# Layer 1's convolution as 64x64 quadrants, with layer 0's sums turned back by TensorE

## The edit

Layer 0 turns its sums to natural order before its Relu: banks 1 to 7 as soon as they have been copied to SO, bank 0 after the statistics, whose results stand in it. Scale and bias of the batch norm are turned by the same matrix with two matmuls of one column and copied to `natural`; the Relu then reads the banks of PSUM. Layer 1's input is so in natural order, and its convolution is built as layer 0's: each 128x128 block-diagonal matmul becomes two of 64x64, two banks are worked on at a time, and the banks come in the order 0, 2, 1, 3, 4, 6, 5, 7. The weights of conv2 are loaded and masked in natural order.

```diff
-                            block_weights(v, WC[i], ps9, "half_perm" if q else "half_nat")
+                            block_weights(v, WC[i], ps9, "half_nat")
...
-                BANKS = [0, 2, 1, 3, 4, 6, 5, 7] if layer == 0 else list(range(NBANK))
+                BANKS = [0, 2, 1, 3, 4, 6, 5, 7]
+                natural = sb("natural", [128, 2])
                 whole = [max(BANKS.index(2 * b), BANKS.index(2 * b + 1)) + 1 for b in range(NB)]
...
-                        if layer == 0:
-                            for n in range(0, NBANK, 2):
+                        for n in range(0, NBANK, 2):
+                            if quantiser:
                                 quantiser.pe_before(t, n)
                                 quantiser.pe_before(t, n + 1)
...
-                        else:
-                            for k in range(NBANK):
-                                for tap in range(TAPS):
-                                    mm = t.matmul(bank(k), WC[1][:, tap, :], patch(src, k, tap), start=(tap == 0),
-                                                  stop=(tap == TAPS - 1))
-                                mm.then_inc(c_ps, 1)
+                            for tap in range(TAPS):
+                                for i in range(2):
+                                    k = BANKS[n + i]
+                                    for h in range(HALVES):
+                                        r, o = 64 * h, 64 * (h ^ i)
+                                        mm = t.matmul(PS[o:o + 64, k, :], WC[layer][r:r + 64, tap, r:r + 64],
+                                                      patch(src, k, tap)[r:r + 64], start=(tap == 0),
+                                                      stop=(tap == TAPS - 1), skip_group_check=True)
+                            mm.then_inc(c_ps, 2)
...
+                        def to_natural(k):
+
+                            for h in range(HALVES):
+                                o = 64 * (h ^ (k // 2 % 2))
+                                mm = t.matmul(PS[o:o + 64, k, :], K["to_nat"][:, 64 * h:64 * h + 64],
+                                              SO[:, BANK * k:BANK * k + BANK], start=True, stop=True,
+                                              skip_group_check=True)
+                            mm.then_inc(nat_ps, 1)
+
+                        if not layer:
+                            for k in range(1, NBANK):
+                                t.wait_ge(s_sb, k + 1)
+                                to_natural(k)
                         gn.pe(t, 1, K["mean_pair"][:, :])
+                        t.wait_ge(normed, 1)
                         if layer:
-                            t.wait_ge(normed, 1)
                             for k in range(NBANK):
...
+                                to_natural(k)
+                        else:
+                            t.matmul(PS[:, 0, 128:129], K["to_nat"][:, :], gn.scale[:, 0:1], start=True, stop=True)
+                            t.matmul(PS[:, 0, 129:130], K["to_nat"][:, :], gn.bias[:, 0:1], start=True,
+                                     stop=True).then_inc(nat_ps, 1)
+                            t.wait_ge(border, 1)
+                            to_natural(0)
...
                         if not layer:
-                            a.wait_ge(normed, 1)
-                            for b in range(NB):
+                            a.wait_ge(nat_ps, NBANK)
+                            a.activation(natural[:, :], PS[:, 0, 128:130], ACT.Copy)
+                            a.drain().then_inc(border, 1)
+                            for b in (1, 2, 3, 0):
+                                if b == 0:
+                                    a.wait_ge(nat_ps, NBANK + 1)
                                 a.activation(P2[:, b, 1:H + 1, 1:W + 1],
-                                             SO[:, PX * b:PX * b + PX].rearrange("p (y x) -> p y x", y=H), ACT.Relu,
-                                             scale=gn.scale[:, 0:1], bias=gn.bias[:, 0:1])
+                                             PS[:, 2 * b:2 * b + 2, :].rearrange("p a (y x) -> p (a y) x", x=W),
+                                             ACT.Relu, scale=natural[:, 0:1], bias=natural[:, 1:2])
```

More of the change, by code:

```diff
@@ L632, in _ @@
                         for h in range(HALVES):
-                            if q == 2:
-                                load(RAW1[:, q, :, :].rearrange("o (j h i) t -> o j h (i t)", j=NJ, h=2)[:, :, h],
-                                     w.rearrange("o (j i) t -> o j (i t)", i=NI))
-                            else:
-                                load(RAW1[:, q, 64 * h:64 * h + 64, :], w)
+                            load(RAW1[:, q, 64 * h:64 * h + 64, :], w)
                     for i, name in enumerate(("bn1_g", "bn1_b", "bn2_g", "bn2_b")):
```

## What the kernel has to compute

```python
def _adder3x3(x, w):
    ...
    def per_co(wc):
        return -jnp.sum(jnp.abs(patches - wc), axis=-1)
    ...
out = _adder3x3(_conv3x3(x, conv1_w, stride=1), add1_w)
out = jax.nn.relu(_bn_train(out, bn1_g, bn1_b))
out = _adder3x3(_conv3x3(out, conv2_w, stride=1), add2_w)
out = _bn_train(out, bn2_g, bn2_b)
return jax.nn.relu(out + x)
```

## Where the time went without the edit

| what | value |
|---|---|
| time, median of 3 runs | 3935.15 us (3934.74 to 3935.42) |
| the profiled execution's own time | 3933.44 us |
| its span in the profile | 3931.6 us |
| PE, DVE, ACT, POOL busy | 3267.5, 3075.4, 2899.3, 906.8 us |
| span from 592.3 to 627.0 us: layer 0's convolution | PE busy 34.39 us |
| 640 to 1595 us: layer 0's loop over Z | PE 926.62, DVE 921.13, ACT 928.22 us busy |
| 1616.7 to 1681 us: layer 1's convolution | PE busy 64.30, DVE 15.12, ACT 4.27 us |
| 1694 to 2650 us: layer 1's loop over Z | PE 925.26, DVE 911.71, ACT 928.51 us busy |

### Its profile

The page is one execution under the profiler, slowest core; times in us unless marked ns, Lnnn a source line. Parts: engine busy times, 40 slices in busy tenths (PEclk is TensorE's granted clock), DMA queues, the critical chain, the costliest instruction groups (busy, mean ns, idle before and its releaser), DMA issues. The chain is left out here.

```text
span 3931.6 us, 58571 instructions
## 1 busy us (share of the span) xinstructions
PE 3267.5 (83%) x22186; PEld 1296.8 (33%) x22186; DVE 3075.4 (78%) x3332; ACT 2899.3 (74%) x2954; POOL 906.8 (23%) x974
## 2 busy tenths in 40 slices
PE   3777559999999999899999999997586786786666
PEld 2455333233333333333333334433132232232222
DVE  5888667999999999489999999983376666666555
ACT  1777325999999999399999999980365665656655
POOL 1100000000000000000000000000577777777775
PEclk8677669999999999999999999998797898888777
DMA  2200000000000000000000000000213123122211
GB/s 47 104 1 1 1 3 1 1 2 2 1 1 1 2 2 1 1 1 2 1 1 1 1 2 1 2 1 19 55 53 73 53 58 74 53 63 69 58 53 43
DMA packets 117620, 89.55 MB, mean 23 GB/s; under 512 B 96496, under 2 KB 98576, under 8 KB 117340
## 3 DMA queue, kind: packets, MB, share of 16 engines
q0 software_dynamic: 28672, 58.78, 5.3%
q1 hardware_dynamic: 87036, 26.30, 3.0%
q10 hardware_dynamic: 1632, 0.56, 0.1%
HBM read 65.60 MB, written 19.96 MB: 22 GB/s over the span
## 5 line engine op out<-in xcount | busy, mean ns | idle before, releaser
L1582 ACT ACTIVATE adder_layer_Z<-adder_layer_CP,AN 128x2048 f32 x984 | 1873.6, 2003 | 33.5 <-PE PS L1543 32.7
L1543 PE MATMUL PS<-adder_layer_Z,c_adder_out 128*32 128x512 f32 x16896 | 1844.5, 593 | 58.9 <-ACT adder_layer_Z L1582 32.2
L1628 DVE TENSOR_SCALAR adder_layer_Z<-adder_layer_CP,AW 128x2048 f32 x1128 | 1369.7, 1280 | 47.4 <-PE PS L1543 33.5
L1543 PEld LDWEIGHTS PS<-adder_layer_Z,c_adder_out 128*32 128x32 f32 x16896 | 648.7, 110 | 1254.3 <-issue 1173.6
L1999 POOL DMA_INDIRECT sampler_G<-neighbours,sampler_IDX x896 | 851.3, 950 | 372.7 <-issue 272.8
L2286 ACT ACTIVATE sampler_HY<-PS,G_hat 128x512 f32<-128x512 f32 x512 | 308.5, 685 | 274.7 <-PE PS L2165 212.3
L1635 DVE SCALAR_TENSOR_TENSOR adder_layer_Z<-adder_layer_CP,AW,adder_layer_Z 128x1024 f32<-128x1024 f32 x384 | 476.3, 1282 | 33.5 <-issue 33.5
L2058 DVE TENSOR_TENSOR sampler_G<-sampler_G,PS 128x1792 f32<-128x1792 f32 x64 | 129.3, 2021 | 157.2 <-DMA sampler_G<-neighbours,sampler_IDX 152.5
L2288 ACT ACTIVATE sampler_HY<-sampler_HY 128x2048 f32<-128x2048 f32 x128 | 244.5, 1910 | 9.0 <-issue 0.4
L1500 POOL MEMSET XP<- 128x4624 f32 x1 | 4.0, 3951 | 1046.8 <-PE PS L1559 1046.8
L1495 POOL MEMSET adder_layer_CP<- 128x4624 f32 x2 | 7.9, 3954 | 1020.2 <-POOLq L1490 1020.1
(11 more groups left out here) (380 smaller groups left out, 2816.3 us busy)
## 6 DMA issues: line engine op xcount, KB each, us to landing
sampler_G<-neighbours,sampler_IDX POOLq DMA_INDIRECT x896
neighbours<-top_k_zero SPq DMA_DIRECT2D x16, 578.0 KB, 7.3
neighbours<-sampler_HT SPq DMA_DIRECT2D x256, 32.0 KB, 1.7
X<-in_x SPq DMA_DIRECT2D x8, 256.0 KB, 6.4
out<-X SPq DMA_DIRECT2D x8, 256.0 KB, 3.1
P<-in_L_conv_conv_w SPq DMA_DIRECT2D x4, 144.0 KB
P<-in_L_conv_add_w SPq DMA_DIRECT2D x4, 144.0 KB
RAW<-in_L_conv_w SPq DMA_DIRECT2D x4, 144.0 KB
```

The lines of the kernel that those rows point to most:

```text
L1543: mm = t.matmul(PS[32 * j:32 * j + 32, k, :], K["adder_out"][:, 32 * i:32 * i + 32], Z[:, r % SLOTS, j, c:c + BANK], start=False, stop=Fal ...
L1582: op = a.activation(z(r, j), seen(ch, ty, tx), ACT.Relu, bias=ANf[:, weight(ty, tx, j, i)])
L1628: op = v.tensor_scalar(z(r, j), seen(ch, ty, taps[0]), AWf[:, weight(ty, taps[0], j, i)], 0.0, ALU.subtract, ALU.max)
```

## Expected

Layer 1's convolution stands alone on the path, and the loop after it, with PE, DVE and ACT near 97% busy, mostly cannot recover a later start. -30 + 2.6 + 1.5 + 5.5 = -20.4 us, giving 3914.7 us, range 3908 to 3922.

## On the chip

Run time went down by 0.67%.

The changed kernel takes 3909.12 us (median of 3 runs, 3907.68 to 3909.19) where the kernel before took 3935.15 us: a ratio of 0.9933, 95% interval 0.9915 to 0.9951, or 26.0 us less. Run again later beside other runs of the kernel before (3934.64 us), it took 3909.46 us, a ratio of 0.9936 (0.9919 to 0.9952), or 25.2 us less. The forecast of 3914.7 us is a ratio of 0.9948 and lies inside both intervals.

A forecast was written before the change was run, and what follows sets the result against it.

The forecast's parts named there:

- The convolution: Layer 1's convolution: as quadrants it takes 34.4 us, as in layer 0, instead of 64.2 us; about 30 us removed.
- Turning banks 1 to 7 ahead of the statistics' matmul: Layer 0 on PE: seven banks at 0.9 us each delay the statistics' matmul from 1607.6 to 1610.2 us; adds 2.6 us.
- Turning scale and bias: Layer 0, between statistics and Relu: two one-column matmuls, a copy to `natural` and its drain add 1.5 us together.
- DVE's late start by the third image's box sum: Before layer 1's loop: DVE begins Z some 6.5 us after the convolution, not 1.1; with the second copy, adds 5.5 us.
- The loop over Z itself, the later layers and layer 0's convolution stay as they are: Rest of the kernel: the loop over Z, the later layers and layer 0's convolution are unchanged; no term in the sum.
- The way to end slower, a worse rhythm of the loop: Layer 1's 956 us loop: ACT and DVE alternately wait for Z slots; 3% costs 29 us, about 3943 us; slower 0.02.

The follow-up runs named there:

- the kernel with one bank at a time: Changed kernel with layer 1's quadrant matmuls reordered: all nine taps of one bank, then of the other of the pair; 3929.70 us.
- the kernel with the turning alone: Changed kernel with layer 1's convolution back as full-array matmuls in the old bank order, leaving only the turning of layer 0's sums; 3933.59 us.

## Afterwards

### Why the prediction was right, and what it missed

The main cause of the gain is that layer 1's convolution runs on four quadrants of the array at once: from 64.1 to 33.6 us, 30.5 us less in both of two traces of each kernel. With the same 64x64 matmuls ordered so that mostly two quadrants work at a time it took 52.9 us, and the kernel 20.2 us more. The other engines had little to do in this stretch (before, DVE was busy for 15.1 and ACT for 4.3 of its 64.3 us) and waited for its end, so the gain was not hidden. Three prices of 9.2 us together came back: 2.8 us for turning layer 0's sums, 5.3 us for a later start of DVE on Z, and 1.1 us in the loop behind it. In these stages, from layer 0's last matmuls to the end of layer 1's first chunk, 21.3 us are gained, for a forecast of 20.4; measured were 26.0 and, repeated, 25.2 us. The mechanism was forecast rightly. That the sum of the stages comes so close owes something to luck, since one price was put 1.1 us too high and another 0.9 us too low; and the measured 3909.12 us lies near the fast end of the range of 3908 to 3922, for gains outside these stages, which the forecast did not have (see the last point but one).

- **The convolution, forecast at -30 us: right.** Layer 0 already ran it so, in 34 us, and its rows carried over. Of the Trainium skill, the page "TensorEngine Tiling (Array Packing)", section "Tiling Modes", says that 64x64 makes four tiles, which "operate independently"; this agrees with the trace of the kernel with one bank at a time, in which a step took 0.43 us with two or with four quadrants in it.
- **Turning banks 1 to 7 ahead of the statistics' matmul, forecast at +2.6 us: right.** It was 2.4 us. PE was turning until 1611.0 us while DVE had been ready since 1608.4.
- **Turning scale and bias, forecast at +1.5 us: too large.** It was 0.4 us net. The two small matmuls, the copy and its drain put 0.9 us more between the statistics and the Relu (1.21 us for 0.27); the estimate took each small matmul at the 0.6 us that it needs on a PE that has gone slow. But PE, having just turned seven banks, was still at a granted clock of 1.00 (2.4 GHz) between 1611 and 1615 us, and the statistics' two matmuls took 0.38 us each in place of 0.51 to 0.59, which gives back some 0.4 us: the turning pays part of its own way. The Relu, which now reads PSUM, took 4.50 in place of 4.64 us. Before, the granted clock was 0.74 on average from 1604 to 1611 us and 0.50 from there to 1616.6.
- **DVE's late start by the third image's box sum, forecast at +5.5 us: right in kind, 0.9 us short.** PE's first matmuls on Z came 5.3 us later. The first chunk after them took 1.1 us longer, a term that the forecast did not have: PE, idle for 6.6 us instead of 1.4, began the chunk at 1.2 GHz. Left out, this one box sum gives back 6.4 us: the kernel takes 3903.05 us. The 5.3 us came in every trace with this box sum in this place, the 1.1 us not: in the kernel with one bank at a time PE was idle as long, but was back at 2.4 GHz sooner, and the chunk took 473.3 us, as before. That the loop over Z, with three engines near 97% busy, does not make up for a late start was the step most open to doubt, and it held.
- **"The loop over Z itself, the later layers and layer 0's convolution stay as they are": true of the work, not of the time of one execution.** Outside the four stages the traces differ by a few us without the change: 1600.2 and 1602.8 us to the end of layer 0 in two traces of the same kernel, 485.2 and 482.85 us for the second chunk, where in the longer one PE had fallen to 1.2 GHz behind a wait of 2.2 us. The rest behind the second layer was 1.1 to 1.7 us shorter in the changed kernel; over all eight traces it was 1253.7 to 1255.8 us, and among the shortest is the kernel with the turning alone.
- **The 4 to 5 us between 21.3 and 25.2 or 26.0 are settled for the traces and open for the medians.** The spans of the traces differ by 24.2 and 22.2 us. In the first pair the 3.1 us beyond the four stages (21.1 us in that pair) are 2.3 us of the second chunk and 1.7 us of the rest, less 0.9 us at the start; in the second pair 0.8 us is left. The two traced executions of the kernel before, 3933.44 and 3932.88 us, were 1.7 us below the medians of their runs, and the second one of the changed kernel was 1.2 us above its own. So the medians lie further apart than the traces, and no trace shows by what. A kernel with the turning alone, which begins its convolution 2.8 us later, took 3933.59 us for 3934.64 us, and the kernel before with 18 needless one-column matmuls more on PE took 3931.97 us for 3934.36 us, both with an interval that holds no difference. Where added instructions put the later code may matter; that is argued, not shown. The intervals of the two measurements of the change hold 21 us as well.
- **The way to end slower, a worse rhythm of the loop, did not come:** both chunks took the old time, but for the 1.1 us.

### What to carry to other kernels

Where a block-diagonal matmul has blocks of 64 by 64 on an engine that sets the pace, quadrants can nearly halve its time, as here from 64.1 to 33.6 us, if the matmuls of independent accumulators alternate so that all four are in use; it was worth 2.8 us of work elsewhere to bring the data to an order that allows it. Then look at what the new order of completion does to the work that hung on the old one: here an image that was whole early became whole last, and 5.4 us of DVE's work slid onto the path, for a price of 6.4 us. Work that is not needed until later, as the third image's box sum was not for the first chunk, is the first candidate to be moved from such a place (it was left out here, but moving it was not tried).

### What the runs showed of the hardware that was not expected

- PE overlaps work of the next accumulation with the end of the last where their quadrants differ: with taps ordered bank after bank, 18 steps of 0.43 us took the time of about 14 (6.07 us a bank). Of the Trainium skill, the page "TensorE: Matmul & The Clock Gate", section "The mechanism" of its Part 3, has weight loads pulled ahead and matmuls strictly in order, in start and end. This trace doesn't show which matmul of the two banks ended first, but the starts do not agree with it: the next bank's first matmuls start at 1641.25 us, when three steps of this bank's last taps, at 1641.66, 1642.09 and 1642.52 us, are still to start. Which record belongs to which bank is inferred from the even step of 0.43 us. The matmuls too, and not the loads alone, ran beside each other across the switch.
- An idle PE can cost more than its idle time, and the same idle time does not always. After 6.6 us idle it had 24 records in the next 5 us at a granted clock of 0.50 in both traces of the changed kernel, and the chunk behind took 1.1 us longer; after 6.59 us idle in the kernel with one bank at a time it had 32 at a mean of 0.67, and the chunk lost nothing; after 1.7 us idle it had 44 at 1.00. In the loop itself, waits of 1.44 and 2.20 us with four records between them were followed by 0.51 and a chunk 2.4 us longer in one trace of the kernel before, and waits of 1.12 and 1.87 us by 1.00 in the other. The other way, seven banks of turning kept PE fast through the statistics.
- PE waits up to 2.2 us at turns of the loop for nothing that the profile shows, which is taken here to be its own instructions, in every trace here, at turns that differ between kernels. Most cost nothing, as DVE and ACT hold three slots of Z ahead.
- Two traces of one kernel differ by 2.6 us over the same first 1600 us, and 2.9 us of difference are there before layer 0's convolution (it starts at 592.3 and 595.2 us). A difference of that size in a single trace is no finding, even if five other traces agree with one of the two.
